# Row maxima turned by VectorE in 32 x 32 squares, z by add and multiply, and og normalised and rounded at other places

**Trace summary.** The page is one execution under the profiler, slowest core; times in us unless marked ns, Lnnn a source line. Parts: engine busy times, 40 slices in busy tenths (PEclk is TensorE's granted clock), DMA queues, the critical chain, the costliest instruction groups (busy, mean ns, idle before and its releaser), DMA issues.

```text
span 4169.9 us, 106026 instructions
## 1 busy us (share of the span) xinstructions
PE 3789.4 (91%) x36896; PEld 3219.0 (77%) x36896; DVE 3178.8 (76%) x6351; ACT 1838.9 (44%) x2305; POOL 3543.8 (85%) x2196
## 2 busy tenths in 40 slices
PE   0039999999999999999999999999999999999998
PEld 0027888888888888888888888888888888888886
DVE  7947777777777777777777777777777777777775
ACT  0004444444444444444444444444444444444443
POOL 0038999999999999999999999999999999999995
PEclk6559999999999999999999999999999999999998
DMA  7926666676767676767676766667676767676764
GB/s 301 365 49 176 180 180 184 177 187 172 187 175 187 173 189 173 188 173 188 173 187 177 185 180 179 185 175 189 171 186 175 189 172 188 174 188 174 188 170 124
DMA packets 439286, 764.39 MB, mean 183 GB/s; under 512 B 69452, under 2 KB 108492, under 8 KB 437196
## 3 DMA queue, kind: packets, MB, share of 16 engines
q1 hardware_dynamic: 394200, 742.98, 65.9%
q10 hardware_dynamic: 45056, 21.00, 1.9%
HBM read 272.70 MB, written 84.16 MB: 86 GB/s over the span
## 4 chain that ended last, share of the span: by engine, by line
POOL 52%; issue 33%; SPq 4%; DMA 4%; PE 3%; DVE 3%; POOLq 1%; DVEq 0%; ACT 0%; ACTq 0%
POOL key_sums L404 18%; POOL xn L373 11%; POOL og L392 7%; POOL xn L351 7%; POOL xb L384 6%; SPq L245 2%; DMA xs<-in_x_dram 2%; PE psum L804 2%; DVE gn_stats L586 1%; POOL row_rstd L367 1%; SPq L253 1%; DMA rsum_all<-rsum_rows 1%; POOL og_lo L396 1%; PE psum L853 1%; PE psum L866 0%
## 5 line engine op out<-in xcount | busy, mean ns | idle before, releaser
L631 DVE TENSOR_REDUCE neg_max<-psum 128x2 f32<-128x512 f32 x2048 | 1315.9, 685 | 223.3 <-PE psum L853 223.1
L404 POOL TENSOR_TENSOR key_sums<-probs 128x1024 f32<-128x1024 f32 x512 | 1220.6, 2396 | 202.6 <-ACT probs L469 202.6
L469 ACT ACTIVATE probs<-psum 128x1024 f32<-128x1024 f32 x1024 | 1049.0, 1024 | 558.0 <-PE psum L866 557.9
L866 PE MATMUL psum<-qs,ks 99*128 99x256 f32 x4096 | 680.8, 288 | 69.7 <-ACT probs L469 69.3
L853 PE MATMUL psum<-ks,qs 97*128 97x256 f32 x4096 | 658.7, 283 | 16.3 <-DMA ks<-stage_k 12.7
L485 ACT ACTIVATE og_hi<-og 128x512 fp32r<-128x512 f32 x256 | 161.7, 632 | 1111.8 <-POOL og L392 1111.8
L853 PEld LDWEIGHTS psum<-ks,qs 97*128 97x128 f32 x4096 | 597.6, 190 | 68.4 <-issue 8.3
L866 PEld LDWEIGHTS psum<-qs,ks 99*128 99x128 f32 x4096 | 560.1, 191 | 97.4 <-ACT probs L469 96.3
L373 POOL TENSOR_SCALAR xn<-xn,row_mv,row_rstd 128x256 f32<-128x256 f32 x512 | 619.7, 1226 | 0.0
L881 PE MATMUL psum<-probs,v 128*32 128x256 f32 x8192 | 499.1, 384 | 1.6 <-issue 1.2
L673 DVE RECIPROCAL rsum<-psum 128x128 f32<-128x128 f32 x256 | 243.6, 952 | 250.1 <-PE psum L896 250.1
(11 more groups left out here) (127 smaller groups left out, 7694.0 us busy)
## 6 DMA issues: line engine op xcount, KB each, us to landing
qs<-stage_q SPq DMA_DIRECT2D x1536, 128.0 KB, 2.4
ks<-stage_k SPq DMA_DIRECT2D x1536, 128.0 KB, 3.0
xs<-in_x_dram SPq DMA_DIRECT2D x16, 4096.0 KB, 12.2
xt<-in_x_dram SPq DMA_DIRECT2D x128, 512.0 KB, 4.1
xb<-in_x_dram SPq DMA_DIRECT2D x128, 512.0 KB, 3.7
rsum_all<-rsum_rows SPq DMA_DIRECT2D x256, 256.0 KB, 3.1
out_dram<-xb SPq DMA_DIRECT2D x128, 512.0 KB, 3.5
rsum_rows<-rsum ACTq DMA_DIRECT2D x256, 64.0 KB, 2.8
```

The source lines that it names most:

```text
L404: nc.gpsimd.tensor_tensor(key_sums[:, m, :, :], probs[:, m, 0, :, :], probs[:, m, 1, :, :], ALU.add)\
L469: nc.scalar.activation(probs[:, unit // 2, unit % 2, :, :].rearrange("p g q -> p (g q)"), st_psum.rearrange("p b n -> p (b n)"), ACT.Exp). ...
L631: nc.vector.tensor_reduce(neg_max[:, :, unit + 4 * h], sm_psum[:, h, :].rearrange("p (q k) -> p q k", q=NQ), X, ALU.max, negate=True).then ...
L866: last = nc.tensor.matmul(st_psum[:, g // 2, (g % 2) * S:(g % 2 + 1) * S], ks[par][0:ROWS_ALL, 4 * m + g, col * S + k * P:col * S + (k + 1 ...
```

**Starting point.**

| What | Before |
|---|---|
| Time, median of 3 runs | 4173.23 us (4171.88 to 4173.26) |
| Profiled execution, its own time | 4171.68 us |
| Profiled execution, its span | 4169.9 us |
| TensorE matmul busy | 3789.4 us (91%) |
| TensorE weight load busy | 3219.0 us (77%) |
| VectorE busy | 3178.8 us (76%) |
| ScalarE busy | 1838.9 us (44%) |
| GpSimd busy | 3543.8 us (85%) |

**Task.**

```python
mu = jnp.mean(m, axis=-1, keepdims=True)
var = jnp.mean(jnp.square(m - mu), axis=-1, keepdims=True)
m_norm = (m - mu) * jax.lax.rsqrt(var + EPS) * ln_w + ln_b
q = _to_heads(m_norm @ wq.T, B, s, i, h, d)
k = _to_heads(m_norm @ wk.T, B, s, i, h, d)
v = _to_heads(m_norm @ wv.T, B, s, i, h, d)
gate = jax.nn.sigmoid(_to_heads(m_norm @ wg.T + bg, B, s, i, h, d))
...
logits = jnp.einsum('bihqd,bihkd->bihqk', q, k) / jnp.sqrt(jnp.asarray(d, q.dtype))
logits = jnp.where(pair_mask, logits, jnp.asarray(-1000000000.0, q.dtype))
attn = jax.nn.softmax(logits, axis=-1)
o = jnp.einsum('bihqk,bihkd->bihqd', attn, v)
o = o * gate * mv
...
o = o @ wo.T + bo
...
x = x + _L0_conv_ref(_gn(x), ...)
```

**Change tried.** The maxima of a column are turned by four VectorE transposes of 32 x 32 squares into an SBUF tile, from which the two parts are made; TensorE's transposes and its waits around them go, and so does the part of the PSUM bank. For this the tile of maxima is widened from 8 to 32 columns, cleared once. GpSimd makes z as (x + (-mean)) * rstd in place of (x - mean) * rstd, with a small multiply that negates the means. `normalise` of a pair's first column moves from the start of the next turn to the end of its own, ahead of the addition of bo; ScalarE's rounding of it moves behind the first exponential of the next turn. The load of the stacked q waits for the transposed scores to be done.

```diff
--- before.py
+++ after.py
...
@@ -64,7 +65,9 @@
         ident = sb("ident", [P, P])
         mean_mat = sb("mean_mat", [P, P])
         minus_half = sb("minus_half", [P, 4])
+        minus_one = sb("minus_one", [P, 4])
         pool_carrier = sb("pool_carrier", [P, 1])
+        row_minus = sb("row_minus", [P, 4])
         ln_eps = sb("ln_eps", [P, 4])
         ones_col = sb("ones_col", [P, 32])
         wait_carrier = sb("wait_carrier", [P, 1])
@@ -126,7 +129,9 @@
         zt = [sb("zt_hi", [P, NC, 2 * S], F32R), sb("zt_lo", [P, NC, 2 * S], F32R)]
         vt = [sb(f"v{b}", [P, 2, NQ, HD]) for b in range(2)]
         gt = [sb(f"gt{b}", [P, NM, 2 * S]) for b in range(2)]
-        neg_max = sb("neg_max", [P, NQ, NH])
+
+        neg_max = sb("neg_max", [P, NQ, SQUARE])
+        shift_rows = sb("shift_rows", [SQUARE, S])
         shift = sb("shift", [NH, 2, S], F32R)
         rsum = sb("rsum", [P, P])
         rsum_all = sb("rsum_all", [P, 2, NM, S])
...
@@ -306,7 +311,7 @@
                     load_x(pair + 4)
                 if left >= 2:
 
-                    sp.wait_ge(s_drained["q"], 2 * pair + 6)
+                    sp.wait_ge(s_st, 8 * pair + 8)
                     load_mask(pair + 2, par)
                     stack_q(pair + 2, par)
 
...
@@ -363,19 +369,20 @@
             def make_rstd(pair):
                 pool.wait_ge(s_row_stats, pair + 1)
                 nc.gpsimd.tensor_tensor(row_rstd[:, :], row_mv[:, :, 1], ln_eps[:, :], ALU.add).then_inc(s_row_rstd, 1)
-                pool.wait_ge(s_row_rstd, 2 * pair + 1)
+                nc.gpsimd.tensor_tensor(row_minus[:, :], row_mv[:, :, 0], minus_one[:, :], ALU.mult).then_inc(s_row_rstd, 1)
+                pool.wait_ge(s_row_rstd, 3 * pair + 2)
                 nc.gpsimd.tensor_tensor(row_rstd[:, :], row_rstd[:, :], minus_half[:, :], ALU.pow)\
                          .then_inc(s_row_rstd, 1)
 
             def make_z(pair):
 
                 for r in range(NQ * 2):
-                    last = nc.gpsimd.tensor_scalar(xn[:, r, :], xn[:, r, :], row_mv[:, r, 0:1], row_rstd[:, r:r + 1],
-                                                   ALU.subtract, ALU.mult)
+                    last = nc.gpsimd.tensor_scalar(xn[:, r, :], xn[:, r, :], row_minus[:, r:r + 1], row_rstd[:, r:r + 1],
+                                                   ALU.add, ALU.mult)
                 last.then_inc(s_z, 1)
 
             def carry_rstd(pair):
-                pool.wait_ge(s_row_rstd, 2 * pair + 2)
+                pool.wait_ge(s_row_rstd, 3 * pair + 3)
                 nc.gpsimd.tensor_tensor(pool_carrier[:, :], minus_half[:, 0:1], minus_half[:, 0:1], ALU.mult)
 
             def add_bo(pair, half, par):
@@ -412,15 +419,13 @@
             affine(2)
 
             def body(pair, half, par, first, left):
-                if not first:
-                    normalise(2 * pair - 2, 0)
                 if left >= 2:
                     make_rstd(pair + 2)
                     if first:
                         carry_rstd(pair + 2)
                     else:
 
-                        pool.wait_ge(s_row_rstd, 2 * (pair + 2) + 2)
+                        pool.wait_ge(s_row_rstd, 3 * (pair + 2) + 3)
                 if not first:
                     og_lo(2 * pair - 2, 0)
                 if left >= 2:
@@ -436,10 +441,10 @@
                     shift_x(pair + 3)
                 add_keys(2 * pair + 1, 0)
                 add_keys(2 * pair + 1, 1)
+                normalise(2 * pair, 0)
                 add_bo(pair, half, par)
 
             over_pairs(pool, body)
-            normalise(LAST - 1, 0)
             og_lo(LAST - 1, 0)
             normalise(LAST, 1)
             og_lo(LAST, 1)
@@ -471,7 +476,7 @@
 
             def send_shift(c, col, par):
 
-                for r, made in enumerate((s_hi["m"], s_shift)):
+                for r, made in enumerate((s_hi["shift"], s_shift)):
                     act.wait_ge(made, c + 1)
                     dst = qs[par][SHIFT_ROW + r:SHIFT_ROW + r + 1, :, col * S:(col + 1) * S].bitcast(F32)
                     act.dma_start(dst, shift[:, r, :].bitcast(F32)).then_inc(s_shift_row, 16)
@@ -499,6 +504,8 @@
             def body(pair, half, par, first, left):
                 c = 2 * pair
                 exps(c, 0)
+                if not first:
+                    og_hi(c - 2, 0)
                 exps(c, 1)
                 if not first:
                     store_rsum(c - 1, 1)
@@ -531,11 +538,11 @@
                     drain_hi("k", 0, pair + 2, par)
                 if left >= 1:
                     send_shift(c + 1, 0, 1 - par)
-                og_hi(c - 1, 0)
                 if left >= 2:
                     drain_hi("k", 1, pair + 2, par)
 
             over_pairs(act, body)
+            og_hi(LAST - 1, 0)
             store_rsum(LAST, 1)
             og_hi(LAST, 1)
 
...
@@ -632,12 +640,19 @@
                                             X, ALU.max, negate=True).then_inc(s_max[h], 1)
 
             def split_shift(c):
-                dve.wait_ge(s_filled["m"], c + 1)
+
+                for h in range(2):
+                    dve.wait_ge(s_max[h], 4 * c + 4)
+                for b in range(P // SQUARE):
+                    last = nc.vector.transpose(shift_rows[:, :].rearrange("h (q b t) -> h b q t", q=NQ, t=SQUARE)[:, b, :, :],
+                                               neg_max[SQUARE * b:SQUARE * (b + 1), :, :])
+                last.then_inc(s_shift_turned, 1)
                 if not (isinstance(c, int) and c == 0):
                     dve.wait_ge(s_shift_row, 32 * c)
-                nc.vector.tensor_copy(shift[:, 0, :], m_psum).then_inc(s_hi["m"], 1)
-                dve.wait_ge(s_hi["m"], c + 1)
-                nc.vector.tensor_tensor(shift[:, 1, :], m_psum, shift[:, 0, :].bitcast(F32), ALU.subtract)\
+                dve.wait_ge(s_shift_turned, c + 1)
+                nc.vector.tensor_copy(shift[:, 0, :], shift_rows[0:NH, :]).then_inc(s_hi["shift"], 1)
+                dve.wait_ge(s_hi["shift"], c + 1)
+                nc.vector.tensor_tensor(shift[:, 1, :], shift_rows[0:NH, :], shift[:, 0, :].bitcast(F32), ALU.subtract)\
                          .then_inc(s_shift, 1)
 
             def drain(kind, number, pair, par):
@@ -827,16 +842,6 @@
                                 n += 1
                 last.then_inc(s_filled[kind], 1)
 
-            def run_shift(c):
-
-                pe.wait_ge(s_max[0], 4 * c + 4)
-                pe.wait_ge(s_max[1], 4 * c + 4)
-                if not (isinstance(c, int) and c < 2):
-                    pe.wait_ge(s_rsum, c - 1)
-                for q in range(NQ):
-                    last = nc.tensor.transpose(m_psum[:, q * P:(q + 1) * P], neg_max[:, q, :], ident[:, :])
-                last.then_inc(s_filled["m"], 1)
-
             def run_sm(c, col, half, par, unit):
 
                 if col == 0:
@@ -883,12 +888,10 @@
                                                     start=(k == 0), stop=(k == 1))
                 last.then_inc(s_o, 1)
 
-            def run_sums(c, more):
+            def run_sums(c):
 
                 if not (isinstance(c, int) and c == 0):
                     pe.wait_ge(s_rsum, c)
-                if more:
-                    pe.wait_ge(s_shift, c + 2)
                 for m in range(NM):
                     pe.wait_ge(s_key_sums, 2 * c + m + 1)
                     for q in range(NQ):
...
@@ -914,11 +916,10 @@
                     run_st(c, 0, par, unit)
                     if left >= 1:
                         run_job(kind, number, pair, 1, par)
-                run_shift(c + 1)
                 if not first:
                     run_job("out", 0, pair, -1, par)
                 run_weighted(c, 0, pair, par)
-                run_sums(c, True)
+                run_sums(c)
 
                 c = 2 * pair + 1
                 next_half = half if par == 0 else half + 1
@@ -945,10 +946,8 @@
                 run_st(c, 1, par, 3)
                 if left >= 2:
                     run_job("k", 0, pair, 2, par)
-                if left >= 1:
-                    run_shift(c + 1)
                 run_weighted(c, 1, pair, par)
-                run_sums(c, left >= 1)
+                run_sums(c)
                 if left >= 2:
                     run_job("k", 1, pair, 2, par)
                 for b, (k0, n0, d0) in list(held.items()):
```

More of the change, by code:

```diff
@@ L18 @@
 STAT_TOKENS = 32
+SQUARE = 32
 MASK_ROW = 96
@@ L28 @@
         ("g", 0): 1, ("g", 1): 0, ("out", 0): 1, ("out", 1): 0}
-KINDS = ("zt", "q", "k", "v", "g", "out", "m")
+KINDS = ("zt", "q", "k", "v", "g", "out")
 PASSES = ((0, 0), (0, 1), (1, 0))
@@ L141, in build_msa @@
         sum_psum = psum[:, 5, 0:P]
-        m_psum = psum[0:NH, 5, P:P + S]
         job_psum = [psum[:, 6, :], psum[:, 7, :]]
@@ L173, in build_msa @@
         s_filled = {k: sem(f"s_{k}_filled") for k in KINDS}
-        s_hi = {k: sem(f"s_{k}_hi") for k in ("zt", "q", "k", "m")}
+        s_hi = {k: sem(f"s_{k}_hi") for k in ("zt", "q", "k", "shift")}
```

(4 more changed lines are left out.)

**Forecast.** TensorE and GpSimd were taken to share the limit; with z faster, TensorE's 0.7 us idle plus 0.45 us removed, over 128 pairs, is 147 us, giving 4026 us; 14 us allowed for remaining waits makes 4040 us, range 3985 to 4205.

**After the run.** Run time went up by 5.1%.

The changed kernel takes 4387.89 us (median of 4 runs, 4375.6 to 4391.48) against 4173.24 us before: a ratio of 1.0507, with a 95% interval of 1.0493 to 1.0522. It is 5% slower, or 1.68 us for each of the 128 pairs of columns.

The account below looks back on a forecast made before the run.

Parts of the forecast that it names:

- the far side: GpSimd's z costs the same in either form, its loop grows 0.2 us per pair, 4199 us; chance of slower 0.30.
- VectorE's share: VectorE gets eight small transposes per pair, estimated 1.2 us, but is busy only 306.77 of 395.72 us.
- z is the slow form: GpSimd's subtract with multiply, 1227 ns, looks slow; add with multiply was expected at least 0.33 us shorter.
- z decides: Four faster z operations per pair free over 1.3 us on GpSimd, pay for 0.2 us added; TensorE becomes the limit.
- TensorE's 0.7 us of idle per pair: TensorE, busy 386.79 of 395.72 us in the steady part, was to win back 0.7 us per pair.
- og's placement: Placing og's rounding later was said to hide nothing new on that engine.
- 0.45 us per pair for TensorE's transposes: TensorE's next matmul starts 0.14 and 0.31 us later behind its eight-column transposes; removing them alone buys little.
- Two tied loops: TensorE and GpSimd share the limit at about 30.0 us per pair, linked through og_lo and the exponentials.

**Why the prediction was wrong.**

The prediction was 4040 us, with 4199 us as the far side; measured were 4387.89 us. The main cause of the measured outcome is that the small copy and subtraction which split the turned maxima now read SBUF in place of PSUM, and in that form VectorE waits until GpSimd's running operation ends. In the changed kernel the copy takes 1705 ns in the median and the subtraction 893, where each took 412 ns from PSUM. With the turned rows written to PSUM and nothing else undone the kernel took 4096 us: 292 us for the place of one tile. A single needless SBUF copy per column, added to the kernel before, cost 249 us by itself.

- **VectorE's share (the step that failed).** The prediction added only eight transposes, 1.2 us per pair by an estimate that named no row, and set them against VectorE's 6.7 us of idle time. The transposes measured 232 ns each, 1.9 us per pair, which that idle time does bear. The diff also moved the source of the copy and the subtraction from PSUM to SBUF, and the prediction put that at nothing, without a reason. Over the run they took 437.3 and 230.4 us, where before each took 105.5 us (256 times 412 ns): 457 us more, 3.6 us per pair. Nor was the place of this in VectorE's order weighed: the rows' DMA and the drain of q stand right behind it, and TensorE waited 193.3 us for that drain and 126.2 us for the rows, 319.5 us together, where it had waited 0.6 us for the two before.
- **Why it waits.** That these operations end with GpSimd's is shown: of the 256 copies of the changed kernel 254 ended 0.13 to 0.16 us behind the end of a GpSimd operation, and the two that met none took 280 ns. Why the engines exclude each other no run shows. The Trainium skill says in "GPSIMD Engine Reference", section "Key points", that GpSimd shares its SBUF interfaces with VectorE, with contention for VectorE instructions in a two-port mode or with two SBUF inputs. The page "VectorE: DVE Perf Modes" of the Trainium skill, section "Mode 2×_2P", says that a copy from SBUF to SBUF can use both read ports, in float32 too, and that one from PSUM can't. The traces agree with both: the undisturbed copy took 280 ns from SBUF and 412 ns from PSUM, the SBUF copy and the subtraction of two SBUF tensors wait, and the same two from PSUM stay at 411 ns beside the same GpSimd.
- **z is the slow form (right, and underrated).** A time at least 0.33 us shorter per operation was expected; it fell from 1227 to 566 ns, 0.66 us.
- **z decides (wrong in size).** The forecast gain of 147 us was 90 us from TensorE's 0.7 us of idle per pair, which the faster z was to free, and 58 us from its transposes. The faster z alone gave 4 us, with og's placement 9 us. TensorE's idle time was not all due to GpSimd: the matmuls of the transposed scores waited for the exponentials as long with the fast z (6.8 us against 6.7 in 400 us, of 8.9 us of idle time). With all of the change and the rows in PSUM the gain was 75 us, and TensorE's idle time fell by about 20 us, where 90 were forecast. This term was counted as fully recoverable without asking what each wait ended on. Without the wait for GpSimd the time, 4096 us, would have lain inside the stated range and 56 us above the forecast.
- **0.45 us per pair for TensorE's transposes (about right, under a condition).** With z fast and og moved, taking the transposes from TensorE, by way of PSUM, brought 4162 down to 4096 us, 66 us against the 58 us that 0.45 us gives. With z and og as before it brought nothing (4172 against 4173 us). Both runs also hold the later load of the stacked q, which was not tested alone.
- **Two tied loops (right).** TensorE's and GpSimd's loops were said to share the limit. The faster z alone gave 4 us, taking the transposes from TensorE alone less than 1 us, and both together with og's new place, without the SBUF wait, 75 us (4171 to 4096).
- **The far side.** The prediction's slow case, 4199 us, was a z that costs the same in either form, so that one more tiny GpSimd operation adds 26 us. It looked for the danger on GpSimd's own work. The loss lay in what GpSimd's work does to VectorE.
- **og's placement (right as far as tested).** It was said to hide nothing new. With TensorE still making the transposes it changed the time by 0.1% (4166 to 4162 us); with the transposes gone it was never taken apart from z.

**What to carry to other kernels.**

When an edit moves a VectorE operand from PSUM to SBUF, price that operation anew: if both ends of a float32 copy or both inputs of a two-tensor operation come to lie in SBUF while GpSimd is busy, count on a wait up to the end of GpSimd's operation, at times of the next ones too; here a 412 ns copy became 1705 ns. Then look at what stands behind it in VectorE's order and who waits for that. Keep one operand in PSUM where a bank is free, or keep GpSimd's operations short. And where two engines share the limit, test edits together as well as alone: here each useful half was worth nothing without the other.

**What the runs showed of the hardware.**

- A VectorE copy of 8 x 256 float32 elements from SBUF to SBUF took 280 ns with no GpSimd operation under way and 1680 to 2010 ns in the median of the three kernels that had it beside a busy GpSimd; it then ended 0.13 to 0.16 us behind the end of a GpSimd operation. From PSUM it took 403 to 414 ns in every kernel here.
- A subtraction of two SBUF tensors of that size took 411 ns, or ended 0.26 to 0.29 us behind the end of a GpSimd operation.
- VectorE does not always get in between two GpSimd operations: where they stood back to back the copy waited over two ends or more in 32 of 256 cases in one kernel and 123 of 256 in another. The longest took 4.41 us, over the rest of one GpSimd operation and all of the next two.
- Other VectorE operations from SBUF to SBUF did not wait: the layer norm statistics, 128 x 256, took 396 to 428 ns in every kernel, also in the one with the needless copy, where nearly all of them lay beside running GpSimd operations. The transposes into SBUF took 224 to 240 ns in the changed kernel, half of them beside GpSimd.
- GpSimd was slower in places too: the addition of bo, 128 x 1024, which in the changed kernel begins while VectorE's subtraction still runs, took 2565 ns in the median there and 2394 with the rows in PSUM. With the turned rows alone, in SBUF, og took 1446 ns in the median against 1282 before.
- GpSimd's operation with two per-partition scalars on 128 x 256 took 1227 ns as subtract and multiply and 566 ns as add and multiply. Its operations on two tensors showed no such gap: og_lo, a subtraction, and og, a multiplication, both took 1.29 us on 128 x 512.
- VectorE's transposes of two 32 x 32 squares took 232 ns into SBUF and 248 ns into PSUM.
